# A two-layer routed network on one core: side work put in another order in every stage, and other engines for some weight pieces

## What was changed

The order of side units in nearly all stages is new, and a few sizes and transfers with it. No product is left out. The core of the diff:

```diff
-FIRST_HALF = -(-HALF // P)
+def half_of(e, h):
+    end = 2 * P if e == 0 else HALF
+    return slice(end, CAP) if h else slice(0, end)
+def width_of(e, h):
+    return half_of(e, h).stop - half_of(e, h).start
...
-DVE_PIECES = (5, 7)
+DVE_PIECES = (0, 1, 5, 7)
...
-SPIN = {"first scores": 12, "logits": 5, "slots": 16, "first rows": 13, "next rows": 4, "first hidden": 4}
+SPIN = {"first scores": 6, "first rows": 16, "next rows": 4, "first hidden": 4}
...
-        use("score", [(0, 1), (2, 3)] if long else [(0,), (1,), (2,), (3,)])
-        use("out", [(6,), (7,)])
+        use("score", [(0, 1), (2, 3)] if long else [(0,), (1,), (2,)])
+        use("out", [(6,), (7,)] if long else [(6,), (7,), (3,)])
...
-            yield from logits(c)
-            yield from behind
-        yield from down_chunk(NCH - 1)
+        last = NCH - 1
+        two_largest(last)
+        down(last - 1, 3)
+        rows_of(last - 1, 3)
+        yield
+        down(last, 0)
+        yield
+        product("turn2", "cnt", last)
+        places(last)
+        dve.append(("digits", last))
+        rows_of(last, 0)
+        dve.append(("at", last))
+        rows_of(last, 1, 2, 3)
+        for s in ("gap", "pick1_sub", "back_rows"):
+            dve.append((s,))
+        for t in range(1, QT):
+            down(last, t)
+            yield
+        inverse(last - 1)
+        inverse(last)
-    weights = chain([None] * 4, split0(1), [None] * DELAY, split_expert(0))
+    weights = chain([None] * 6, split0(1), [None] * DELAY, split_expert(0))
...
         if e == 1:
-            yield from turn_in(0, FIRST_HALF, ST)
+            yield from turn_in(0, 2, ST)
         yield from split_expert(e)
+        if e == 2:
+            product("turn3", "last_gate")
+            dve.append(("last_gate_in",))
+            yield
...
-    for j in range(FIRST_HALF):
+    for j in range(2):
         spin(SPIN["next rows" if j else "first rows"], 6)
...
     def tail_weights():
-        yield
+        for n in range(2):
+            for q in range(4):
+                dve.append(("abs", n, q))
+                yield
...
-                if q % 2:
-                    yield
+                yield
...
+            if n + 1 == 3 * B and u > 2:
+                next(following, None)
...
-            if u > (6 if n + 1 < 3 * B else 2):
+            if u > 6 if n + 1 < 3 * B else u > 3 and u % 2:
                 next(following, None)
...
-            if n or u:
+            if 0 < u < IT1 if n == 0 else u % 2:
                 next(combining, None)
...
+    for i in range(FT):
+        if i in (0, 3, 6):
+            adapted(i // 3 + 1)
+        ffn_unit(0, i)
     for c in range(1, NCH):
-        adapted(c)
-    for c in range(NCH):
-        ffn_chunk(c)
+        for i in range(FT):
+            ffn_unit(c, i)
...
-            if i == 3:
+            if i == 2:
                 sp.dma_start(aqkv[:, :, :], A["attn_qkv"]).then_inc(ld["aqkv"], 16)
...
-            for a in range(4):
-                to, at = slice(a * HR, (a + 1) * HR), (a ^ 1) * HR
-                sp.dma_start(swap_t[n % 2][to, :], same_t[n % 2][at:at + HR, :]).then_inc(ld[f"swap{n % 2}"], 16)
+            for a in range(2):
+                sp.dma_start(swap_t[n % 2][a:P:2, :], same_t[n % 2][1 - a:P:2, :]).then_inc(ld[f"swap{n % 2}"], 16)
```

More of the change, by code:

```diff
@@ L291, in plan @@
     fold = folded(1)
-    run(weave(attention(1), chain(some(fold, 2), later_input(2), fold, rotated("k", 2), later_input(3), rotated("q", 2), value_tiles(2))))
+    run(weave(attention(1), chain(some(fold, 2), later_input(2), fold, later_input(3), rotated("k", 2), rotated("q", 2), value_tiles(2))))
     share_banks(False)
@@ L301, in plan, with up_units @@
     use("turn2", [(6,)])
-    def up_chunk(c):
-        for i in range(HT):
+    def up_units(c, first, end, between=None):
+        for i in range(first, end):
             product("work", "up", c, i, 0)
@@ L310, in up_chunk, with down, rows_of, two_largest @@
             act.append(("hid_hi", c, i))
+            if between:
+                next(between, None)
             dve.append(("hid_lo", c, i))
             yield
[L314 to L318, removed]
-            yield
-    routing = []
+    def down(c, t):
+        product("down", "down", c, t)
+    def rows_of(c, *tiles):
+        for t in tiles:
+            dve.append(("xrow", c, t))
     def logits(c):
-        spin(SPIN["logits"], 6)
         product("turn2", "lgT", c)
         act.append(("lg_row", c))
-        routing.append(route_chunk(c))
-        yield
[L330 to L337, removed]
+    def two_largest(c):
         dve.append(("second", c))
-        if not last:
-            yield
         dve.append(("m16", c))
         dve.append(("first_row", c))
[L343 to L347, removed]
+    def places(c):
         dve.append(("pos", c))
         dve.append(("place", c))
[L350 to L361, removed]
+    def inverse(c):
         if c == 0:
@@ L377, in split_expert, with routed_behind_first @@
                 yield
-    ups = [up_chunk(c) for c in range(NCH)]
-    run(weave(flush(), some(ups[0], 3)))
+    ups = up_units(0, 0, HT)
+    run(weave(flush(), ups))
     pool.append(("phase0",))
-    def all_chunks():
[L384 to L390, removed]
+    def routed_behind_first(c):
+        two_largest(c)
+        yield
+        product("turn2", "cnt", c)
+        places(c)
+        yield
+        dve.append(("digits", c))
+        yield
@@ new lines, in all_chunks @@
+    def all_chunks():
+        yield from ups
+        yield from up_units(1, 0, 2)
+        logits(0)
+        yield
+        yield from up_units(1, 2, 3)
+        product("turn2", "lg", 0)
+        dve.append(("first", 0))
+        yield from up_units(1, 3, HT)
+        two_largest(0)
+        for t in range(QT - 1):
+            down(0, t)
+            yield
+        rows_of(0, 0, 1, 2)
+        logits(1)
+        yield
+        down(0, 3)
+        rows_of(0, 3)
+        product("down", "cnt", 0)
+        places(0)
+        yield
+        product("turn2", "lg", 1)
+        dve.append(("digits", 0))
+        dve.append(("first", 1))
+        for c in range(2, NCH):
+            between = routed_behind_first(c - 1)
+            yield from up_units(c, 0, 2, between)
+            if c == 2:
+                dve.append(("at", 0))
+            yield from up_units(c, 2, HT, between)
@@ L391, in all_chunks @@
             if c == NCH - 1:
                 use("down", [(3,), (4,), (5,), (0,), (1,), (2,)])
-            yield from logits(c)
-            yield from behind
-        yield from down_chunk(NCH - 1)
-    weights = chain([None] * 4, split0(1), [None] * DELAY, split_expert(0))
+            for t in range(QT - 2):
+                down(c - 1, t)
+                if c == 2 and t == 0:
+                    inverse(0)
+                yield
+            rows_of(c - 1, 0)
+            dve.append(("at", c - 1))
@@ new lines, in all_chunks @@
+            if c < NCH - 1:
+                down(c - 1, 2)
+                yield
+            logits(c)
+            yield
+            rows_of(c - 1, 1, 2)
+            if c == NCH - 1:
+                down(c - 1, 2)
+                yield
+            else:
+                down(c - 1, 3)
+                rows_of(c - 1, 3)
+            product("turn2", "lg", c)
+            dve.append(("first", c))
+            if c < NCH - 1:
+                inverse(c - 1)
+            yield
+        last = NCH - 1
@@ L398, in plan @@
+        inverse(last)
+    weights = chain([None] * 6, split0(1), [None] * DELAY, split_expert(0))
     for _ in all_chunks():
         next(weights, None)
-        routing = [g for g in routing if next(g, "ended") != "ended"]
-    while routing:
-        routing = [g for g in routing if next(g, "ended") != "ended"]
+    run(weights)
     act.append(("slots",))
-    dve.append(("gap",))
-    dve.append(("pick1_sub",))
     act.append(("gate_exp",))
     act.append(("pick1_exp",))
-    for s in ("back_rows", "back_kept", "back_gates"):
-        dve.append((s,))
+    dve.append(("back_kept",))
@@ L412, in plan @@
+    dve.append(("back_gates",))
     use("work", [(0,), (1,), (2,), (3,)])
@@ L523, in plan @@
             gather(e + 1)
-            if e == 1:
-                product("turn3", "last_gate")
-                dve.append(("last_gate_in",))
             if e == 3:
@@ L561, in tail_weights @@
     def tail_weights():
-        yield
+        for n in range(2):
+            for q in range(4):
+                dve.append(("abs", n, q))
+                yield
         for b in range(B):
             dve.append(("lbw", b))
+            product("work", "total", b)
+            dve.append(("scale", b))
             yield
@@ L574, in tail_weights @@
             for q in range(4):
-                dve.append(("abs", n, q))
-                if q % 2:
[L577 to L581, removed]
                 dve.append(("tern", n, q))
-                if q % 2:
-                    yield
```

(55 more changed lines are left out.)

## What the kernel has to compute

```python
def reference(x, cond_8, ...):
    # layer 0
    w = einsum("bg,got->bot", cond_8, cond_weight * mask)      # one matrix for each batch entry
    x = einsum("bnt,bot->bno", x, w) + bias
    x = x + attention(x)                  # 2 heads of 128, rotary on half the head, causal softmax
    x = x + picked_mlp(x)                 # silu(x Wu) * (x Wg), then Wd: one expert of 8 for each batch entry
    logits = x @ Wg.T                     # routed experts: top 2 of 8, capacity 640 tokens of one expert
    x = x + combine(gelu(xe W1a) * (xe W1b) @ W2)              # xe: 8 x 640 gathered rows
    # layer 1
    x = x + two_picked_and_one_shared_mlp(x)                   # width 1024, gelu(gate) * up
    x = x + min_gru(x)                                         # h = a h + b along the tokens
    x = x @ (W_base + lora).T + b                              # weights mixed for each batch entry
    x = x + ternary_ffn(x)                                     # gelu, width 1024
```

## Baseline

| what | value |
|---|---|
| median of 3 runs | 993.82 us |
| the profiled execution's own time | 994.64 us |
| its span in the profile | 993.4 us |
| mean granted TensorE clock | 0.996 of full speed |
| TensorE matmul busy | 948.7 us (96%), 4918 matmuls |
| TensorE weight load busy | 781.0 us (79%) |
| VectorE busy | 520.9 us (52%) |
| ScalarE busy | 445.7 us (45%) |
| GpSimd busy | 278.9 us (28%) |
| chain that ended last | TensorE 76%, VectorE 11%, ScalarE 5%, issue 4%, DMA 2% |

### Its profile

The page is one execution under the profiler, slowest core; times in us unless marked ns, Lnnn a source line. Parts: engine busy times, 40 slices in busy tenths (PEclk is TensorE's granted clock), DMA queues, the critical chain, the costliest instruction groups (busy, mean ns, idle before and its releaser), DMA issues.

```text
span 993.4 us, 13248 instructions
## 1 busy us (share of the span) xinstructions
PE 948.7 (96%) x4918; PEld 781.0 (79%) x4918; DVE 520.9 (52%) x964; ACT 445.7 (45%) x831; POOL 278.9 (28%) x251
## 2 busy tenths in 40 slices
PE   5989999999999999989998999999999999998998
PEld 2667867777779999989776888888888888876786
DVE  5745453466646655577467433333333333688544
ACT  2555565423155444555344334244343342325775
POOL 1333221402066575464351024032040230100000
PEclk9999999999999999999999999999999999999999
DMA  7130001202325434432521301103003002000011
GB/s 265 42 109 22 22 1 64 75 22 85 107 54 129 135 115 132 165 101 75 176 58 32 127 1 48 80 1 127 1 1 127 0 22 106 1 1 0 1 43 43
DMA packets 22449, 67.49 MB, mean 68 GB/s; under 512 B 4770, under 2 KB 12210, under 8 KB 19570
## 3 DMA queue, kind: packets, MB, share of 16 engines
q1 hardware_dynamic: 16658, 39.89, 11.4%
q0 software_dynamic: 5440, 26.50, 8.9%
q10 hardware_dynamic: 288, 0.26, 0.1%
HBM read 55.09 MB, written 9.45 MB: 65 GB/s over the span
## 4 chain that ended last, share of the span: by engine, by line
PE 76%; DVE 11%; ACT 5%; issue 4%; DMA 2%; SPq 1%; POOL 0%; another core or an unknown queue 0%; ACTq 0%; DVEq 0%; POOLq 0%
PE banks L1008 16%; PE banks L1010 15%; PE banks L1009 15%; PE banks L1240 4%; PE banks L1241 4%; PE banks L1239 4%; PE banks L1098 3%; PE banks L1082 2%; PE banks L1289 2%; PE banks L1288 2%; PE banks L1275 1%; PE banks L1276 1%; PE banks L1089 1%; DVE state L1961 1%; PE banks L1166 1%
## 5 line engine op out<-in xcount | busy, mean ns | idle before, releaser
L1008 PE MATMUL banks<-input_hi,mlp_hi 128*128 128x512 f32 x376 | 150.0, 399 | 0.0
L1010 PE MATMUL banks<-input_hi,mlp_lo 128*128 128x512 f32 x376 | 149.4, 397 | 0.0
L1009 PE MATMUL banks<-input_lo,mlp_hi 128*128 128x512 f32 x376 | 148.8, 396 | 0.0
L1506 ACT CAST hidden_hi<-hidden 128x512 fp32r<-128x512 f32 x96 | 59.6, 621 | 177.5 <-DVE hidden L1902 107.0
L2098 POOL TENSOR_TENSOR mlp_lo<-weight_stage,mlp_hi 128x768 fp32r<-128x768 f32 x32 | 58.9, 1842 | 219.4 <-ACT mlp_hi L1480 219.4
L1908 DVE TENSOR_TENSOR hidden_lo<-hidden,hidden_hi 128x512 fp32r<-128x512 f32 x96 | 66.5, 693 | 71.1 <-ACT hidden_hi L1506 70.4
L1902 DVE SCALAR_TENSOR_TENSOR hidden<-banks,L_expert_weight,gelu 128x512 f32<-128x512 f32 x64 | 48.1, 751 | 99.2 <-PE banks L1010 96.0
L2058 POOL TENSOR_TENSOR ffn_w_lo<-weight_stage,ffn_w_hi 128x512 fp32r<-128x512 f32 x48 | 62.0, 1296 | 88.1 <-ACT ffn_w_hi L1439 87.8
L1008 PE MATMUL banks<-expert_in_hi,ffn_w_hi 128*128 128x320 f32 x256 | 81.1, 317 | 5.7 <-DVE hidden L1834 5.4
L1500 ACT ACTIVATE gelu<-banks 128x512 f32<-128x512 f32 x96 | 57.6, 600 | 62.5 <-PE banks L1010 62.4
L1010 PEld LDWEIGHTS banks<-input_hi,mlp_lo 128*128 128x128 f32 x376 | 70.7, 188 | 16.6
(11 more groups left out here) (332 smaller groups left out, 2153.1 us busy)
## 6 DMA issues: line engine op xcount, KB each, us to landing
weight_stage<-in_packF SPq DMA_DIRECT2D x8, 1536.0 KB, 7.2
weight_stage<-in_shared SPq DMA_DIRECT2D x2, 3072.0 KB, 10.2
expert_output<-y_rows SPq DMA_DIRECT2D x40, 128.0 KB
weight_stage<-in_cond_w SPq DMA_DIRECT2D x4, 512.0 KB, 6.2
residual<-in_xT SPq DMA_DIRECT2D x4, 512.0 KB, 11.0
first_half_swapped<-first_half SPq DMA_DIRECT2D x32, 64.0 KB, 2.0
routed_input<-x_rows SPq DMA_DIRECT2D x16, 128.0 KB, 1.8
weight_stage<-in_ffn_w SPq DMA_DIRECT2D x2, 1024.0 KB, 7.7
```

The lines of the kernel that those rows point to most:

```text
L1008: pe.matmul(o, wh, dh, start=(i == 0), stop=False)
L1009: pe.matmul(o, wh, dl, start=False, stop=False)
L1010: last = pe.matmul(o, wl, dh, start=False, stop=(i == len(terms) - 1))
L1506: act.copy(hiD[n % 4][:, :], prod_t[n % 2][:, :]).then_inc(done)
```

## Measured

New time over old: 0.971, so faster.

The kernel after takes 964.66 us (median of 4 runs, 963.96 to 966.40). Its ratio to the kernel before is 0.971, with a 95% interval of 0.9688 to 0.9731. That is 29 us faster where 10 were forecast, and outside the range of 975 to 993 us.

A forecast was written before the change was run, and what follows sets the result against it. The prediction took TensorE to bound nearly all of the kernel, with matmuls covering 96% of the span. Its terms summed to 12 us, less 2 us for new waits, giving 984 us, between 975 and 993 us.

The forecast's parts named there:

- Reordering side work can win only where its list runs dry or holds work without use, and those places are few and short: Whole kernel: with TensorE's matmuls covering 96% of the span, side-work order can gain only in few, short places.
- 3 us for taking out 20 spins: Routing: twenty spins behind the logits stand on the chain, 4.4 us could go; VectorE often ends the wait, so 3 us.
- the sixteen spins ahead of the slots: Routing: taking out these sixteen was said to gain little, since they mostly fill a wait that stays.
- 3 us for keeping GpSimd on time: Experts: pieces 0 and 1 on VectorE keep GpSimd on time, avoiding a TensorE wait of some 4 us; counted 3 us.
- 1.5 us for starting the first expert on two tiles: Experts: expert 0 starts after two gathered tiles instead of three, saving one transposed tile and its spins; counted 1.5 us.
- 1.5 us for spreading the combining of the experts' rows: Layer-1 MLP: 520 to 540 us holds 79 matmuls against about 87, losing 1.8 us; spreading the combining returns 1.5 us.
- 2 us for starting the FFN before the later adapted chunks: GRU and FFN: this order removes the waits behind the last scan; 2 us counted of a 5.5 us loss.
- the scans themselves remain: GRU: only waits behind the last scan go; the scans stay, with no gain counted for them.
- 1 us for earlier weights and two swap transfers: Head and attention: earlier attention weights and two swap transfers instead of four give an estimated 1 us.
- 2 us less for new waits: Whole kernel: 2 us taken off the 12 us sum of gains for waits the new order might bring.
- the way to the other side: Experts: bunched GpSimd pieces hold up VectorE; three 4 us stalls and the lost 3 us give about 999 us.

## Review

### Why the prediction was wrong

The change made the kernel 29 us faster (993.8 to 964.7 us), because waits of TensorE for VectorE and ScalarE were taken out in five stages at once, 4.7 to 8.8 us in each. TensorE's idle time fell from 44.7 to 29.4 us, its share of the chain that ended last rose from 76% to 91%, and VectorE's fell from 11% to 4%. The forecast had the direction and several mechanisms, but its sum was 12 us less 2, and every stage gained more than was counted for it.

- **"Reordering side work can win only where its list runs dry or holds work without use, and those places are few and short", since matmuls cover 96% of the span.** This is the step that failed. A matmul's record of 0.4 us overlaps the next, which can start 0.23 us later, so a stretch that loses time can still show TensorE busy. The page of before had the better number: its chain was TensorE for 76%, VectorE 11%, ScalarE 5%, issue 4%. In after TensorE holds 91% of the chain with 97% busy. The busy share moved by one point while the kernel lost 3% of its time.
- **Routing: 3 us for taking out 20 spins, matmuls without a use.** The stage gained 8.8 us, and mostly not by the spins. With 36 of them (7.8 us of matmuls) put back alone, it took 1.8 us more. With the old order back and no spins, it took 8.1 us more, as TensorE idled for 11.1 us instead of 5.7 us and its granted clock was 0.97 instead of 0.99. The prediction gave the order of routing work no term of its own. That the sixteen spins ahead of the slots mostly fill a wait was right.
- **Experts: 3 us for keeping GpSimd on time, 1.5 us for starting the first expert on two tiles.** The first mechanism was right and the size too small. With two weight pieces back on GpSimd the stage took 4.8 us more: a VectorE subtraction of 0.5 us took 7.02 us beside five GpSimd pieces in a row, as it had taken 5.68 us in before. To the wait of 4 us belongs the time in which the granted clock was 0.57 behind it, which the prediction left out. The whole stage gained 5.5 us, so that 0.7 us is left for the two tiles; what they are worth wasn't tried alone. The Trainium skill, page "SBUF — State Buffer", section "SBUF: two separate sides", says that the ports shared by VectorE and GpSimd are held for a whole instruction, also against a VectorE operation with two SBUF inputs if the GpSimd instruction reads SBUF, as in this subtraction and these pieces. The trace agrees that one blocks the other, and shows the wait lasting over five GpSimd instructions. In one point it differs: by the page whichever starts first gets the ports, while the subtraction's record of 7.02 us began 0.45 us ahead of the first piece, beside a gather of GpSimd that ended as the first piece began.
- **Layer-1 MLP: 1.5 us for spreading the combining of the experts' rows.** The mechanism was right. The term took one stretch of 20 us, 8 matmuls short, as the whole loss. The 100 us from 20 us behind the first down product hold 428 matmuls in before and 447 in after. The stage gained 5.1 us, and combining at every unit again, alone, cost 4.1 us.
- **GRU and FFN: 2 us for starting the FFN before the later adapted chunks.** The stage gained 4.7 us. With the three later adapted chunks ahead of the FFN again it took 2.3 us more, so that term had the right size for its cause. The missing part goes with the earlier start of the scans, which the prediction took as fixed ("the scans themselves remain"): the first one started 0.3 us behind the start of the last layer-1 down product in before, and 3.3 us ahead of it in after.
- **Head and attention: 1 us for earlier weights and two swap transfers.** The stage gained 6.3 us. Of these, 1.7 us lie ahead of the first product of probabilities and values, about what the term was for. The other 4.6 us lie in attention behind it, where the order of side work had no term: with the side products' bank and one input split as before, 3.8 us came back. The windows of before had been read only coarsely there: between 60 and 80 us they show 81 matmuls, and 89 in after, of not quite the same work.
- **2 us less for new waits, and the way to the other side, that GpSimd's pieces would bunch.** Neither came. After has no VectorE subtraction of this kind above 1.17 us. The one new wait of note, 3.0 us for the first gathered rows, is inside the routing stage that still became 8.8 us shorter.

What stays open: the two lines of the attention change weren't told apart. The causes of the 1.7 us at the head weren't tried one by one. The part of the tail's gain that goes with the earlier scans, where the tail's weight work on VectorE was spread over more units, was read from the traces and not undone. By stage the five things that were put back, each alone, account for 8.1, 4.8, 4.1, 3.8 and 2.3 us, 23.1 of the 30.4 us between the two profiled spans. The medians of the five kernels lie 9.2, 5.1, 4.3, 4.1 and 0.8 us above after's, 23.4 us in all, and the last one is within the noise.

### What to carry to other kernels

Judge a pipelined TensorE by the share of the chain that isn't its own and by matmuls in a stretch of given length against a full stretch, not by its busy share, and sum that deficit over all stages; a small shortfall in every stage adds up. Before pricing matmuls without a use, ask whether they stand in a wait: without them the old routing order took only 0.7 us less, as TensorE idled for 11.1 us instead of 6.3 us. When one in-order engine carries both gathers and weight pieces, look at what stands ahead of the gathers: here two pieces there made the later pieces come in one block that shut VectorE out, and without them they came with gaps.

### What the runs showed of the hardware

VectorE's subtraction with two SBUF inputs took 7.02 us instead of 0.49 us while GpSimd ran five subtractions without a gap (6.21 us). Beside single pieces with gaps of 0.4 to 0.8 us between them, it took 0.49 to 0.84 us. The long record begins before GpSimd's block in that run (413.03 against 413.48 us) and inside it in the kernel before (429.34 against 428.46 us); in both it ends within 0.4 us of the block's end (420.05 and 419.69 us; 435.02 and 434.67 us).

The granted clock fell behind idle stretches of TensorE: with two weight pieces back on GpSimd, 4 us with 0.27 us of matmuls were followed by 4 us at 0.57 on average, so that for most of them it was at the lower of its two levels (1.2 of 2.4 GHz). In the kernel before, 4 us with 0.53 us of matmuls were followed by 4 us at 0.57 as well. With 36 matmuls without a use put back into the routing stage, the clock stayed at 1.00 from 240 to 272 us, where after falls to 0.61 and 0.67, but it still fell to 0.54 and 0.60 in the two windows of 4 us from 272 us, in the expert stage.
